# Turning three of four units of attention probabilities by 32x32 squares on VectorE and DMA, in a two-layer transformer kernel

## The chip, the cores and the metric

One Trainium2 chip, 8 cores, each with 8 of the 64 sequences; the cores don't talk to each other. The time is device microseconds of the slowest core, median of the runs shown.

## The reference

Two layers, each: layer norm, self-attention, residual; layer norm, attention to a context of 77 rows, residual; layer norm, a gated feed-forward, residual. Rows are 128 per sequence and 128 wide, 16 heads of 64, all in fp32:

```python
q, k, v = heads(ln(x) @ Wq), heads(c @ Wk), heads(c @ Wv)      # c: ln(x), then the context
attn = softmax(einsum('bhid,bhjd->bhij', q, k) * DH ** -0.5)
x = einsum('bhij,bhjd->bhid', attn, v).reshape(B, N, 1024) @ Wo + bo + x
a, gate = split(ln(x) @ W1 + b1)                               # 2 x 512
x = a * gelu(gate) @ W2 + b2 + x
```

## The kernel before

**Units and steps.** A core has 8 batches (sequences) per attention. A unit is four heads of one batch, so a batch has 4 units (q, or u, from 0 to 3) and an attention 32; a layer is 64 units and a closing part for the feed-forward. Every engine runs the same loop over steps, and step S makes the scores of unit S. The unit's other work follows at fixed lags: its exponentials one step later (EXP_LAG), its transpose three steps later (T_LAG), the weighing of the values four steps after the batch's last unit was scored (PV_LAG), the projection by Wo five steps after (Y_LAG), and in cross-attention its second half in the step after that (`in_two_steps`, line 199). The lags stand in line 31.

**A unit's path.** TensorE makes scores in one of two banks by three fp32r matmuls, high and low parts (`make_scores`, `three`, lines 560 to 562). VectorE takes the negated maximum (line 977), ScalarE four exponentials with their sums (line 835), VectorE the reciprocals (line 1001), POOL multiplies the probabilities by them (line 547). Then the probabilities are turned, keys onto partitions, in one of two ways. By TensorE: four transposes into a bank (`turn_probs`, line 695), which ScalarE copies to `pt` (line 846). By squares: VectorE turns each 32x32 block where it stands into `sq` (`turn_squares`, line 955), one DMA stores `sq` to an HBM scratch (`turns`, line 435), and one DMA for each 32 keys, four in self-attention, three in cross-attention, loads it with the blocks in place to `pt_sq` (line 441); both are issued by SP, in `move_squares`, which waits for each of them in turn. Of each batch one unit (BY_SQUARES, line 19) goes by squares and three (BY_PE) by TensorE. `weigh_values` (lines 698 to 718) multiplies 16 heads with the values, half 0 (units 0 and 1) and half 1 (units 2 and 3) into two banks, which ScalarE and VectorE copy to `ot` (line 394); `project` (line 728) multiplies by Wo into a part of the first of these banks, and VectorE adds the residual (line 928).

**Items.** Between the units TensorE makes items: products of a head's query and key weights (p), of these with the keys (w, from which the scores are made), the values (v), transposed normalized rows (x), and the feed-forward's (a). Each is written to one of three banks in a ring, then copied: a w by ScalarE (high part, line 809) and VectorE (low part, line 886), a v by VectorE (line 895), an x by VectorE (line 902), ScalarE (line 814) and again VectorE (line 919). `Plan` (lines 74 to 187) says by hand which item is made in which step: for self-attention a count of w items for each of the 8 steps of a group of two batches (line 119), for cross-attention a list of steps (`CROSS_W_AT`, line 49), for values one or two steps after the batch's first unit (line 141). In a step TensorE makes the scores, the step's first item, a turn, a weighing, a projection, the other items, and last the x items that aren't marked `first`.

**Order on VectorE.** In a step (lines 970 to 1036): maximum, low part of the first item, low part of rows, reciprocal, turn by squares, copy of half 1 of the weighing, other items, residual and statistics. VectorE, SP and POOL each run their instructions in order. POOL also splits weights (line 538), adds biases (line 514) and makes inverse deviations (line 505). SP's queue holds the loads of weights as well, issued at fixed steps (lines 446 to 471).

Of the kernel before, what the change touches and what calls it, by code (L numbers as in the profile page):

```python
# [12 lines left out]
P = 128  # L13
# [5 lines left out]
BY_SQUARES = 1  # L19
BY_PE = UPB - BY_SQUARES  # L20
LAYERS = 2
# [9 lines left out]
EXP_LAG, T_LAG, PV_LAG, Y_LAG = 1, 3, 4, 5  # L31
# [17 lines left out]
CROSS_W_AT = ([-7] + 4 * [-6] + [-4] + 3 * [-3] + 3 * [-2] + 2 * [-1] + 2 * [1],  # L49
              [2, 3, 4, 4, 5, 5, 6, 7, 8, 8, 9, 9, 10, 11, 12, 13])  # L50
# [23 lines left out]
class Plan:  # L74
# [13 lines left out]
    def __init__(self):  # L88
# [10 lines left out]
        for L in range(LAYERS):  # L99
# [12 lines left out]
            for g in range(1, SELF.groups):  # L112
                if (L, g) == (0, 1):

                    self.rows(base, L, 0, g, moments=-6, norm=-2)
                else:
                    self.rows(base + (g - 1) * U, L, 0, g)
                a = 0
                for s, count in enumerate((0, 0, 3, 1, 0, 1, 2, 1)):
# [18 lines left out]
            for n in range(2):  # L138
                for b in range(B):
                    for half in range(2):  # L140
                        late = 1 if n else half if b % 2 else 0
                        self.put(base + n * UNITS + b * UPB + 1 + late, ("v", L, n, b, half))
# [56 lines left out]
def in_two_steps(n, b):  # L199

    return n == 1 and b < B - 1
# [23 lines left out]
def block_kernel(nc, x_in, ctx_in, wqk, wv, wo, bo, par, w1, w2, turns, out):  # L225
# [20 lines left out]
    with ctx:  # L246
# [39 lines left out]
        sq = sb("sq", [P, SQUARES, BY_SQUARES * HG, SQUARE])  # L286
        pt_sq = sb("pt_sq", [P, SQUARES, BY_SQUARES * HG, SQUARE])
# [43 lines left out]
        turned, pt_s, squares_turned, stored, moved = sem("turned"), sem("pt_s"), sem("squares_turned"), sem("stored"), sem("moved")  # L331
# [26 lines left out]
        def wait_probs_free(engine, k):  # L358

            if k % UPB < BY_SQUARES:  # L360
                engine.wait_ge(squares_turned, k // UPB * BY_SQUARES + k % UPB + 1)
            else:
                engine.wait_ge(turned, turned_by_pe(k))

# [33 lines left out]
        def _(sp):  # L398
# [29 lines left out]
            def move_squares(L, n, b):  # L428

                ab = att_batch(L, n, b)  # L430
                sp.wait_ge(squares_turned, (ab + 1) * BY_SQUARES)
                squares = PHASES[n].squares
                if ab:
                    sp.wait_ge(moved, moved_by(ab - 1))
                sp.dma_start(turns[:, 0:squares], sq[:, 0:squares].rearrange("p j h c -> p j (h c)")).then_inc(stored, 16)
                sp.wait_ge(stored, 16 * (ab + 1))
                if ab:
                    sp.wait_ge(pv, 2 * ab)
                for j in range(squares):
                    rows = min(SQUARE, (PHASES[n].J - j * SQUARE + 15) // 16 * 16)  # L440
# [652 lines left out]
```

## Time and profile before

| | us |
|---|---|
| median of 3 runs (434.72 to 436.71) | 435.17 |
| the profiled execution, own time | 434.61 |
| its span, slowest core (others from 431.4) | 432.8 |
| busy: TensorE, its weight loads | 420.8, 377.8 |
| busy: ScalarE, VectorE, POOL | 333.0, 313.7, 171.1 |
| granted clock of TensorE, mean of each core | 0.999 to 1.000 |
| HBM read, written (one core) | 17.42 MB, 7.86 MB |

Busy time is the union of an engine's instructions. TensorE's matmuls overlap, each shown to its end, so the durations of single ones add up to more than the engine's time. A row of a group ends with the idle time of the engine just before its instructions and the releaser, what ended that idle time. The chain of waits is followed back from the last instruction, and its pieces are stretches of time that don't overlap.

### The profile page before, as it was taken

The page shows a single profiled execution, that of the slowest core. Times are in us where ns is not written, and L with a number is a line of the kernel's source. Part 1 is how long each engine was busy: PE and PEld are TensorE (multiplying, and loading weights), DVE is VectorE, ACT ScalarE, POOL GpSimd, SP SyncE. Part 2 cuts the span into 40 slices and gives each one's busy share as a digit, 9 for nine tenths or more (in the row PEclk, how much of TensorE's full clock was granted, in tenths as well). Part 3 has the DMA queues.
Part 4 walks back from the last instruction along what each step waited for, and adds up shares of the span by engine and source line. Part 5 has one row for each costly group of instructions (what it writes and reads, how often), then busy time and mean ns, then how long its engine had stood idle before and what let it go on. Part 6 is the DMA issues. An engine that isn't in the chain of part 4 may idle for free.

```text
span 432.8 us, 10613 instructions; the slowest of 8 cores (431.4 to 432.8 us)
## 1 busy us (share of the span) xinstructions
PE 420.8 (97%) x3574; PEld 377.8 (87%) x3574; DVE 313.7 (72%) x780; ACT 333.0 (77%) x1343; POOL 171.1 (40%) x220
## 2 busy tenths in 40 slices
PE   7989999999999999999999999999999999999997
PEld 7878888888997998888988889898899898898897
DVE  2978777797767866865779876869776777676554
ACT  2787887888887888886367978788898788889722
POOL 2546553424232754531222546434433332635220
PEclk9999999999999999999999999999999999999999
DMA  7932011110410134110022111110131111111101
GB/s 194 243 116 63 32 27 48 50 52 29 142 46 17 41 95 144 39 53 17 0 86 87 48 51 51 48 48 28 27 97 51 35 35 37 35 52 50 35 3 48
DMA packets 24374, 25.98 MB, mean 60 GB/s; under 512 B 3648, under 2 KB 19520, under 8 KB 24320
## 3 DMA queue, kind: packets, MB, share of 16 engines
q1 hardware_dynamic: 24320, 25.30, 19.7%
q8 instruction: 29, 0.48, 0.5%
q14 instruction: 25, 0.20, 0.2%
HBM read 17.42 MB, written 7.86 MB: 58 GB/s over the span
## 4 chain that ended last, share of the span: by engine, by line
PE 86%; DVE 5%; DMA 3%; ACT 3%; issue 1%; SPq 1%; POOL 1%; DVEq 0%
PE ot_ps L716 14%; PE ot_ps L728 13%; PE it_ps L560 9%; PE tr_ps L695 9%; PE it_ps L562 8%; PE it_ps L561 8%; PE sc_ps L560 7%; PE sc_ps L561 6%; PE sc_ps L562 6%; PE tr_ps L743 2%; DMA x<-in_x 2%; PE ot_ps L743 2%; PE it_ps L618 1%; ACT probs L835 1%; PE it_ps L580 1%
## 5 line engine op out<-in xcount | busy, mean ns | idle before, releaser
L547 POOL TENSOR_TENSOR probs<-probs,rrec 128x308 f32<-128x308 f32 (+1 forms) x128 | 111.5, 871 | 193.6 <-DVE rrec L1001 193.3
L835 ACT ACTIVATE probs<-sc_ps,nmax 128x128 f32<-128x128 f32 (+1 forms) x512 | 170.8, 355 | 2.5 <-DVE nmax L977 2.1
L835 ACT ACTIVATION_READ_ACCUMULATOR probs<-sc_ps,nmax 128x1 f32 x512 | 109.4, 214 | 0.0
L886 DVE TENSOR_TENSOR w_lo<-it_ps,w_hi 128x312 fp32r<-128x312 f32 (+1 forms) x128 | 73.7, 583 | 34.0 <-ACT w_hi L809 32.6
L809 ACT CAST w_hi<-it_ps 128x312 fp32r<-128x312 f32 (+1 forms) x128 | 64.8, 510 | 29.4 <-PE it_ps L562 26.4
L977 DVE TENSOR_REDUCE nmax<-sc_ps 128x4 f32<-128x308 f32 (+1 forms) x128 | 73.3, 573 | 10.2 <-PE sc_ps L562 9.5
L846 ACT COPY pt<-tr_ps 128x512 f32<-128x512 f32 (+1 forms) x96 | 56.9, 593 | 18.3 <-PE tr_ps L695 17.3
L728 PE MATMUL ot_ps<-wo_sb,ot 128*128 128x128 f32 x512 | 64.7, 275 | 0.0
L728 PEld LDWEIGHTS ot_ps<-wo_sb,ot 128*128 128x128 f32 x512 | 60.8, 192 | 0.0
L695 PE MATMUL tr_ps<-ident,probs 128*128 128x128 f32 (+1 forms) x384 | 57.7, 272 | 0.0
L560 PE MATMUL sc_ps<-w_hi,xt_hi 128*128 128x312 f32 (+1 forms) x128 | 51.5, 402 | 2.3 <-ACT probs L835 2.3
L695 PEld LDWEIGHTS tr_ps<-ident,probs 128*128 128x128 f32 (+1 forms) x384 | 47.7, 143 | 4.9
L716 PE MATMUL ot_ps<-pt,v_sb 128*64 128x128 f32 (+1 forms) x768 | 47.4, 273 | 0.0
L895 DVE COPY v_sb<-it_ps 128x512 f32<-128x512 f32 (+1 forms) x64 | 42.7, 677 | 4.7 <-PE it_ps L562 3.3
L561 PE MATMUL sc_ps<-w_lo,xt_hi 128*128 128x312 f32 (+1 forms) x128 | 45.0, 351 | 0.0
L562 PE MATMUL sc_ps<-w_hi,xt_lo 128*128 128x312 f32 (+1 forms) x128 | 44.8, 350 | 0.0
L716 PEld LDWEIGHTS ot_ps<-pt,v_sb 128*64 128x64 f32 (+1 forms) x768 | 43.1, 137 | 0.0
L560 PE MATMUL it_ps<-xt_hi,a_hi 128*128 128x256 f32 x128 | 38.0, 297 | 2.1 <-DVE xt_lo L919 1.4
L562 PE MATMUL it_ps<-xt_hi,a_lo 128*128 128x256 f32 x128 | 36.1, 282 | 0.0
L561 PE MATMUL it_ps<-xt_lo,a_hi 128*128 128x256 f32 x128 | 36.0, 282 | 0.0
L560 PEld LDWEIGHTS sc_ps<-w_hi,xt_hi 128*128 128x128 f32 x128 | 24.1, 189 | 9.7 <-ACT probs L835 3.7
L394 ACT COPY ot<-ot_ps 128x512 f32<-128x512 f32 x32 | 18.7, 585 | 14.7 <-PE ot_ps L716 14.7
(100 smaller groups left out, 772.7 us busy)
## 6 DMA issues: line engine op xcount, KB each, us to landing
pt_sq<-turns SPq DMA_DIRECT2D x96, 64.0 KB, 2.0
turns<-sq SPq DMA_DIRECT2D x16, 256.0 KB, 2.0
turns<-sq SPq DMA_DIRECT2D x16, 192.0 KB, 1.9
raw<-in_wqk SPq DMA_DIRECT2D x4, 512.0 KB, 5.8
wo_sb<-in_wo SPq DMA_DIRECT2D x4, 512.0 KB, 8.0
raw<-in_wqk SPq DMA_DIRECT2D x4, 448.0 KB, 8.8
hid<-in_wv SPq DMA_DIRECT2D x2, 512.0 KB, 6.8
raw<-in_w SPq DMA_DIRECT2D x2, 512.0 KB, 4.6
```

What stands on the lines that cost most here:

```text
L547: nc.gpsimd.tensor_tensor(pr, pr, rrec[:, k % PRING, :].unsqueeze(2).to_broadcast([P, HG, J]), ALU.mult).then_inc(probs_normed, 1)
L560: nc.tensor.matmul(out_, l_hi, r_hi, start=True, stop=False)
L561: nc.tensor.matmul(out_, l_hi, r_lo, start=False, stop=False)
L562: return nc.tensor.matmul(out_, l_lo, r_hi, start=False, stop=True)
L695: ins = nc.tensor.transpose(tr_ps[0:J, t * P:(t + 1) * P], probs[:, k % PRING, t, 0:J], ident[:])
L716: ins = nc.tensor.matmul(ot_ps[half][DH * (h % 2):DH * (h % 2) + DH, col:col + P], v_sb[0:J, ab % VRING, h * DH:(h + 1) * DH], turned_h, s ...
L728: ins = nc.tensor.matmul(y_ps[:, 0:P], ot[:, half, ch, :], wo_sb[:, n, c, :], start=(c == 0), stop=(c == CHUNKS - 1))
L809: nc.scalar.copy(w_hi[:, w_slot(g), cols], src[:, 0:ph.HI * ph.GJ]).then_inc(item_hi_s, 1)
L835: ins = nc.scalar.activation(probs[:, k % PRING, t, 0:ph.J], sc_ps[k % 2][:, t * ph.JP:t * ph.JP + ph.J], ACT.Exp, bias=nmax[:, k % PRING, ...
L846: nc.scalar.copy(pt[0:J, q - BY_SQUARES, :], tr_ps[0:J, :]).then_inc(pt_s, 1)
L886: nc.vector.tensor_tensor(w_lo[:, w_slot(g), cols], src[:, 0:ph.HI * ph.GJ], w_hi[:, w_slot(g), cols].bitcast(F32), ALU.subtract).then_inc ...
L977: nc.vector.tensor_reduce(nmax[:, k % PRING, :], sc_ps[k % 2][:, 0:HG * ph.JP].rearrange("p (h j) -> p h j", h=HG)[:, :, 0:ph.J], AX.X, AL ...
```

## The change

BY_SQUARES goes from 1 to 3: units 0, 1 and 2 of each batch are turned by squares, unit 3 by TensorE. The turn by squares comes two steps behind the scores (SQUARES_LAG) instead of three, and on VectorE ahead of the low part of the step's first item, or behind it if that item is x. `sq` becomes a ring of two units; the scratch and `pt_sq` hold one unit for each q. SP stores a unit when it is turned, and loads the unit before it then; unit 2's load follows its own store. The weighing waits for the loads of units 0 and 1 ahead of its first half and of unit 2 ahead of its second. The rows of self-attention groups are the first item of their step. All batches but the last of an attention are projected in two steps. The w and v items are put in other steps. The diff is cut to its core; what is left out are the semaphores' and buffers' declarations and the helper that numbers the squares.

```diff
@@ -16,8 +16,9 @@
...
 UPB = HEADS // HG
-BY_SQUARES = 1
+BY_SQUARES = 3
 BY_PE = UPB - BY_SQUARES
+SQ_RING = 2
 LAYERS = 2
...
@@ -28,7 +29,7 @@
...
 
-EXP_LAG, T_LAG, PV_LAG, Y_LAG = 1, 3, 4, 5
+EXP_LAG, SQUARES_LAG, T_LAG, PV_LAG, Y_LAG = 1, 2, 3, 4, 5
 
...
@@ -46,8 +47,8 @@
...
 FF_RESIDUAL_AT = {CLOSING: (0, 1), CLOSING + 1: (2, 3), CLOSING + 3: (4, 5), CLOSING + 5: (6, 7)}
-CROSS_W_AT = ([-7] + 4 * [-6] + [-4] + 3 * [-3] + 3 * [-2] + 2 * [-1] + 2 * [1],
-              [2, 3, 4, 4, 5, 5, 6, 7, 8, 8, 9, 9, 10, 11, 12, 13])
+CROSS_W_AT = (2 * [-7] + 4 * [-6] + 2 * [-4] + 3 * [-3] + 3 * [-2] + 2 * [1],
+              [2, 4, 5, 5, 6, 6, 8, 9, 9, 10, 10, 12, 13, 13, 14, 17])
 PERIOD = max(FF_Y_AT)
...
@@ -114,9 +115,9 @@
...
                 else:
-                    self.rows(base + (g - 1) * U, L, 0, g)
+                    self.rows(base + (g - 1) * U, L, 0, g, first=True)
                 a = 0
-                for s, count in enumerate((0, 0, 3, 1, 0, 1, 2, 1)):
+                for s, count in enumerate((0, 1, 2, 1, 1, 1, 1, 1)):
                     for _ in range(count):
...
@@ -138,8 +139,7 @@
...
                     for half in range(2):
-                        late = 1 if n else half if b % 2 else 0
-                        self.put(base + n * UNITS + b * UPB + 1 + late, ("v", L, n, b, half))
+                        self.put(base + n * UNITS + b * UPB + (2 * half if n else half + 1 if b % 2 else 0), ("v", L, n, b, half))
 
...
@@ -198,7 +198,7 @@
...
 
-    return n == 1 and b < B - 1
+    return b < B - 1
 
...
@@ -425,21 +430,24 @@
...
             load_wo(0, 1)
-            def move_squares(L, n, b):
-
-                ab = att_batch(L, n, b)
-                sp.wait_ge(squares_turned, (ab + 1) * BY_SQUARES)
-                squares = PHASES[n].squares
-                if ab:
-                    sp.wait_ge(moved, moved_by(ab - 1))
-                sp.dma_start(turns[:, 0:squares], sq[:, 0:squares].rearrange("p j h c -> p j (h c)")).then_inc(stored, 16)
-                sp.wait_ge(stored, 16 * (ab + 1))
-                if ab:
-                    sp.wait_ge(pv, 2 * ab)
+            def store_squares(L, n, b, q, k):
+
+                squares, m = PHASES[n].squares, squares_no(k)
+                sp.wait_ge(squares_turned, m + 1)
+                if k >= UPB:
+                    sp.wait_ge(moved[q], moved_by(k // UPB - 1))
+                sp.dma_start(turns[q, :, 0:squares], sq[:, m % SQ_RING, 0:squares]).then_inc(stored[q], 16)
+
+            def fetch_squares(L, n, b, q, k):
+
+                squares, j_rows = PHASES[n].squares, PHASES[n].J
+                sp.wait_ge(stored[q], 16 * (k // UPB + 1))
+                if k >= UPB:
+                    sp.wait_ge(pv, 2 * att_batch(L, n, b))
                 for j in range(squares):
-                    rows = min(SQUARE, (PHASES[n].J - j * SQUARE + 15) // 16 * 16)
-                    sp.dma_start(pt_sq[j * SQUARE:j * SQUARE + rows].rearrange("c i h x -> c i (h x)"),
-                                 turns[:, j].rearrange("(i c) x -> c i x", i=SQUARES)[0:rows]).then_inc(moved, 16)
+                    rows = min(SQUARE, (j_rows - j * SQUARE + 15) // 16 * 16)
+                    sp.dma_start(pt_sq[j * SQUARE:j * SQUARE + rows, q],
+                                 turns[q, :, j].rearrange("(i c) x -> c i x", i=SQUARES)[0:rows]).then_inc(moved[q], 16)
 
...
@@ -469,9 +477,14 @@
...
                         load_raw(L + 1, 0, 1)
-                unit = unit_at(S - T_LAG)
-                if unit and unit[3] == BY_SQUARES - 1:
-                    move_squares(*unit[:3])
+                unit = unit_at(S - SQUARES_LAG)
+                if unit and unit[3] < BY_SQUARES:
+                    L, n, b, q, k = unit
+                    store_squares(*unit)
+                    if q:
+                        fetch_squares(L, n, b, q - 1, k - 1)
+                    if q == BY_SQUARES - 1:
+                        fetch_squares(*unit)
             STORES = (FG, B - 2, B)
...
@@ -708,11 +721,12 @@
...
                 for half in range(2):
-                    if half == 0:
-                        pe.wait_ge(moved, moved_by(ab))
+                    for u in (2 * half, 2 * half + 1):
+                        if u < BY_SQUARES:
+                            pe.wait_ge(moved[u], moved_by(ab))
                     for h in range(half * HEADS // 2, (half + 1) * HEADS // 2):
                         u, t, col = h // HG, h % HG, h % (HEADS // 2) // 2 * P
-                        turned_h = pt_sq[0:J, :, h, :] if u < BY_SQUARES else pt[0:J, u - BY_SQUARES, t * P:(t + 1) * P]
+                        turned_h = pt_sq[0:J, u, :, t * SQUARE:(t + 1) * SQUARE] if u < BY_SQUARES else pt[0:J, u - BY_SQUARES, t * P:(t + 1) * P]
                         ins = nc.tensor.matmul(ot_ps[half][DH * (h % 2):DH * (h % 2) + DH, col:col + P],
...
@@ -948,11 +962,12 @@
...
 
-                ab, squares = att_batch(L, n, b), PHASES[n].squares
+                squares, m = PHASES[n].squares, squares_no(k)
                 dve.wait_ge(probs_normed, k + 1)
-                if q == 0 and ab:
-                    dve.wait_ge(stored, 16 * ab)
-                nc.vector.transpose(sq[:, 0:squares, HG * q:HG * (q + 1), :].rearrange("p j t c -> p t j c"),
+                if m >= SQ_RING:
+                    before, times = (m - SQ_RING) % BY_SQUARES, (m - SQ_RING) // BY_SQUARES + 1
+                    dve.wait_ge(stored[before], 16 * times)
+                nc.vector.transpose(sq[:, m % SQ_RING, 0:squares].rearrange("p j (t c) -> p t j c", c=SQUARE),
                                     probs[:, k % PRING, :, 0:squares * SQUARE].rearrange("p t (j c) -> p t j c", c=SQUARE)
...
@@ -979,8 +994,15 @@
...
                     norm_rows(X)
+                squares = unit_at(S - SQUARES_LAG)
+                squares = squares if squares and squares[3] < BY_SQUARES else None
+                if squares and not any(it[0] == "x" for it in plan.first.get(S, ())):
+                    turn_squares(*squares)
+                    squares = None
                 for it in plan.first.get(S, ()):
                     item_lo(it)
+                if squares:
+                    turn_squares(*squares)
                 def ff_residuals(L, rows):
...
@@ -999,9 +1021,6 @@
...
                     nc.vector.reciprocal(rrec[:, k % PRING, :], rsum[:, k % PRING, :]).then_inc(recips, 1)
-                unit = unit_at(S - T_LAG)
-                if unit and unit[3] < BY_SQUARES:
-                    turn_squares(*unit)
                 unit = unit_at(S - PV_LAG)
...
```

## Rows read from the trace of the kernel before

**Rows 1.** The page: span, and busy us (share of the span) by engine.
```profile
span 432.8 us, 10613 instructions; the slowest of 8 cores (431.4 to 432.8 us)
...
PE 420.8 (97%) x3574; PEld 377.8 (87%) x3574; DVE 313.7 (72%) x780; ACT 333.0 (77%) x1343; POOL 171.1 (40%) x220
```

**Rows 2.** The page: the chain that ended last, by engine and by line.
```profile
PE 86%; DVE 5%; DMA 3%; ACT 3%; issue 1%; SPq 1%; POOL 1%; DVEq 0%
PE ot_ps L716 14%; PE ot_ps L728 13%; PE it_ps L560 9%; PE tr_ps L695 9%; PE it_ps L562 8%; PE it_ps L561 8%; PE sc_ps L560 7%; PE sc_ps L561 6%; PE sc_ps L562 6%; PE tr_ps L743 2%; DMA x<-in_x 2%; PE ot_ps L743 2%; PE it_ps L618 1%; ACT probs L835 1%; PE it_ps L580 1%
```

**Rows 3.** The chain in order of time, 160 to 170 us: start, us, what.
```profile
160.00 0.34 PE sc_ps L560
...
160.63 0.44 PE tr_ps L695 x4
161.07 0.89 PE ot_ps L728 x8
...
162.40 0.44 PE tr_ps L695 x4
...
164.17 0.23 PE it_ps L560
...
166.43 1.90 PE ot_ps L716 x32
```

**Rows 4.** The same chain, 37 to 63 us, self-attention.
```profile
52.47 0.44 PE tr_ps L695 x4
...
58.41 0.12 PE it_ps L561
```

**Rows 5.** Groups by line, shapes apart: count, busy us, mean ns, idle before.
```profile
L846 ACT COPY pt<-tr_ps 128x512 f32<-128x512 f32 x48 | 28.7, 598 | 9.3 <-PE tr_ps L695 9.1
...
L955 DVE STREAM_TRANSPOSE sq<-probs 128x512 f32<-128x512 f32 x16 | 10.9, 681 | 0.0
...
L955 DVE STREAM_TRANSPOSE sq<-probs 128x384 f32<-128x384 f32 x16 | 8.9, 554 | 0.0
```

**Rows 6.** Windows: length, then busy of PE, PEld, DVE, ACT, POOL; clock, DMA.
```profile
42.00:67.00 25.00, 24.86 (x208) 22.21 (x208) 18.84 (x44) 20.88 (x84) 13.91 (x16) 1.00 0.15 42
...
160.00:168.30 8.30, 8.30 (x80) 7.47 (x79) 5.30 (x14) 7.17 (x38) 5.28 (x8) 1.00 0.47 138
```

**Rows 7.** Timeline of VectorE, 56 to 72 us: start, us, instruction, idle before.
```profile
59.31 0.69 DVE L886 TENSOR_TENSOR w_lo<-it_ps,w_hi 128x512 fp32r<-128x512 f32 x1 [0.60 <-ACT w_hi L809]
59.92 0.17 DVE L1001 RECIPROCAL rrec<-rsum 128x4 f32<-128x4 f32 x1
...
63.61 0.68 DVE L955 STREAM_TRANSPOSE sq<-probs 128x512 f32<-128x512 f32 x1
64.21 0.65 DVE L394 COPY ot<-ot_ps 128x512 f32<-128x512 f32 x1
```

**Rows 8.** Timeline of POOL, 40 to 72 us.
```profile
60.17 1.04 POOL L547 TENSOR_TENSOR probs<-probs,rrec 128x512 f32<-128x512 f32 x1 [1.51 <-DVE rrec L1001]
```

**Rows 9.** Timeline of SP, 20 to 75 us: one batch of self-attention.
```profile
52.20 0.34 SPq L435 DMA_DIRECT2D turns<-sq  x1
54.23 1.73 SPq L441 DMA_DIRECT2D pt_sq<-turns  x4
```

**Rows 10.** Timeline of SP, 158 to 200 us: one batch of cross-attention.
```profile
159.53 0.34 SPq L435 DMA_DIRECT2D turns<-sq  x1
161.41 1.27 SPq L441 DMA_DIRECT2D pt_sq<-turns  x3
```

**Rows 11.** The tile pt_sq: idle of its engine, and landing of its loads.
```profile
  issue: 4.8, 21
...
DMA to landing us min/median/max: 1.8/2.0/4.2
```

**Rows 12.** Timeline of VectorE, 160 to 162 us.
```profile
160.67 0.48 DVE L977 TENSOR_REDUCE nmax<-sc_ps 128x4 f32<-128x308 f32 x1
```

**Rows 13.** Who waited for whom: us in total, times, longest.
```profile
PE sc_ps L560 <- ACT probs L835: 2.3, 4, 0.7
```

More of the change, by code:

```diff
@@ L285, in block_kernel @@
         pt = sb("pt", [P, BY_PE, HG * P])
-        sq = sb("sq", [P, SQUARES, BY_SQUARES * HG, SQUARE])
-        pt_sq = sb("pt_sq", [P, SQUARES, BY_SQUARES * HG, SQUARE])
+        sq = sb("sq", [P, SQ_RING, SQUARES, HG * SQUARE])
+        pt_sq = sb("pt_sq", [P, BY_SQUARES, SQUARES, HG * SQUARE])
         ot = sb("ot", [P, 2, CHUNKS // 2, P])
@@ L330, in block_kernel @@
         scores, nmax_s, exps, recips, probs_normed = sem("scores"), sem("nmax_s"), sem("exps"), sem("recips"), sem("probs_normed")
-        turned, pt_s, squares_turned, stored, moved = sem("turned"), sem("pt_s"), sem("squares_turned"), sem("stored"), sem("moved")
+        turned, pt_s, squares_turned = sem("turned"), sem("pt_s"), sem("squares_turned")
+        stored, moved = ([sem(f"{what}{i}") for i in range(BY_SQUARES)] for what in ("stored", "moved"))
         pv, y_half = sem("pv"), sem("y_half")
@@ L360, in wait_probs_free, with squares_no @@
             if k % UPB < BY_SQUARES:
-                engine.wait_ge(squares_turned, k // UPB * BY_SQUARES + k % UPB + 1)
+                engine.wait_ge(squares_turned, squares_no(k) + 1)
             else:
                 engine.wait_ge(turned, turned_by_pe(k))
+        def squares_no(k):
+            return k // UPB * BY_SQUARES + k % UPB
         def moved_by(ab):
@@ L1086 @@
     aps = {k: nc.dram_tensor("in_" + k, v.shape, mybir.dt.from_np(v.dtype), kind="ExternalInput").ap() for k, v in maps[0].items()}
-    turns = nc.dram_tensor("turns", (P, SQUARES, BY_SQUARES * HG * SQUARE), F32, kind="Internal").ap()
+    turns = nc.dram_tensor("turns", (BY_SQUARES, P, SQUARES, HG * SQUARE), F32, kind="Internal").ap()
     y = nc.dram_tensor("out_y", maps[0]["x"].shape, F32, kind="ExternalOutput").ap()
```

## The prediction

> **What bounds the kernel now.** I read the page's busy shares first: TensorE is busy 420.8 of 432.8 us, so it idles 12 us in all [rows 1]. A busy TensorE need not be the bound, so the chain of waits comes second: 86% of it lies on TensorE, VectorE has 5%, ScalarE and the DMA 3% each, and the probability transposes (L695) alone have 9% [rows 2]. Third, the chain in order of time through one batch of late cross-attention: nothing but TensorE, step after step, 8.33 us from the scores at 160.00 to the end of the weighing at 168.33. The four transposes of one unit stand in it with 0.44 us, a half projection with 0.89, one V product of three with 3 x 0.23, the weighing of 16 heads with 1.90 [rows 3]. Self-attention reads the same: a turn is 0.44 us there too, and a w product of two heads is six matmuls of 0.12 [rows 4]. So a unit that TensorE need not turn is worth 0.44 us while TensorE stays the bound; that is the next start less its own, not the 0.60 us of busy time, as matmuls overlap.
>
> **What is taken away.** 2 of 4 units in each of 32 batches go from TensorE to VectorE: 64 x 0.44 = 28.2 us off TensorE. ScalarE loses 64 copies of about 0.6 us [rows 5]; it had slack (20.88 of 25.00 us in one self-attention group) and gives no time of its own [rows 6]. In the first batch of each layer TensorE is not what ends the steps (below), so its 4 units count nothing: -26.4 us.
>
> **What VectorE gets.** 64 more 32x32-block transposes, 0.68 us each in self-attention and 0.55 in cross [rows 5]; the next VectorE instruction starts 0.60 us after one (63.61 to 64.21) [rows 7]. In a self-attention group of 8 steps VectorE is busy 18.84 of 25.00 us [rows 6]; four more turns make 21.24, in a group that TensorE would do in 25.00 - 4 x 0.44 = 23.24. 2.0 us of idle are left of 6.16. VectorE runs in order, so what matters is whether its waits can be filled. The commonest is for ScalarE's rounded w, 0.60 us between the maximum and w_lo [rows 7], and the change puts the turn exactly there, so it costs the chain nothing; in a step with rows it goes between the rows and their low part, where the same kind of wait is. If that cover goes (the probabilities aren't normalized yet), it costs up to 0.60 us. Since it now comes two steps behind the scores, the normalization must be finished one step after it began: POOL's multiply takes 1.04 us and starts 0.25 us after the reciprocal (59.92 to 60.17) [rows 8], and the next maximum is over later than that in steps of 2.9 us; in the two short ones of a group (scores 0.69, half a projection 0.89, one w product 0.72: 2.3 us) I expect a few tenths. Bounds for all 8 groups: 0, and 1.0 us each if only half of the idle is filled (21.24 + 3.08 = 24.3). I take 0.3 x 8 = +2.4 us, nearer the low end because the gap and the turn have the same size. In a late cross batch VectorE is busy 5.30 of 8.30 us [rows 6]; two turns of 0.55 make 6.4 of 7.4, which fits.
>
> A rule speaks against this step. The Trainium skill (VectorE: DVE Perf Modes, The three transpose paths) gives 311 ns for a 128x128 on VectorE in blocks and advises TensorE for a full one (its section Rules for kernel authors). Four at that figure would be an estimated 1.24 us a unit, and the sum would then be VectorE at some 393 us busy and no gain worth having; the row here is 0.68 us for four, so the measurement decides, and the sum goes by it.
>
> **What the DMAs get.** Each squares unit makes one store and three or four loads on SP's queue: ten more of them in a self batch and eight in a cross batch, 288 in the run. Each load holds SP 0.43 us (1.27 for 3, 1.73 for 4), so SP needs 3 x 0.34 + 3 x 1.27 = 4.8 us of a 7.4 us cross batch and 6.2 of an 11.6 us self batch: it fits [rows 9, 10]. Weight loads that share the queue are issued many steps ahead. The trip from turned to landed is what can be late. In self-attention it is 2.03 (52.20 to 54.23) + 1.30 (fourth issue) + 2.0 = 5.3 us [rows 9, 11]; the last squares unit is turned some 2.6 us into its step (an estimate: scores 0.69 and their drain, maximum, rows, then the turn's 0.60) and its half of the weighing comes 3 steps of 2.9 and 1.8 us later, 10.5: 2.6 us to spare, cost 0. In late cross-attention, by the prices of rows 3: the step of the turn is 0.63 + 0.69 + 0.89 = 2.21, the next 0.44 + 0.89 = 1.33, the next 0.44 + 0.69 + 0.44 = 1.57, then 0.44 + 0.95 to the second half: 6.50 us. The turn ends at 160.67 + 0.48 + 0.55 - 160.00 = 1.70 [rows 3, 12], the trip is 1.88 + 0.85 + 2.0 = 4.73 [rows 10, 11]: 6.43. The margin is 0.1 us, and a load for the unit before now lies beside the store. Three batches of each layer have neither w products nor feed-forward work in these steps. Bounds: 0 and 2.1 us each (a load that takes the longest landing seen, 4.2 us [rows 11]); I take 0.4 x 6 = +2.4 us.
>
> **Waits added on TensorE.** Three counters instead of one stand before the weighing, one of them between its halves, 64 waits more. Before the weighing's squares the weight load sits 4.8 us in 21 places with nothing but issuing [rows 11], 0.23 each; the chain gives issuing 1% in all, so most is under running matmuls. Bounds 0 and 32 x 0.23 = 7.4; I take 0.05 x 32 = +1.6 us. The projection in two steps keeps its 2 x 0.89; V and w products only change places; rows first costs TensorE its same transposes. All at 0, hidden by nothing but unchanged in number.
>
> **First batches.** Scores waited for the exponentials 2.3 us in 4 places, two in each layer's first steps [rows 13]. The w products are spread evenly now, and the u1 and u2 turns are gone: steps end on ScalarE. I take back 1.0 of the 2.3; none if the last unit's squares, turned a step later than the only one was, land late.
>
> **Sum:** 434.6 (the profiled execution's own time; its span is 432.8, and the median of the runs shown, 435.17, is 0.1% above) - 26.4 + 2.4 + 2.4 + 1.6 - 1.0 = 413.6 us.
>
> **Rivals.**
> (1) The trips lengthen. Traffic of the turns triples and a store runs beside a load. For: the longest landing was 4.2 against a median of 2.0 [rows 11]. Against: it was a single load just after the initial ones. If every load took 4.2, late cross would lose 2.1 x 6 = 12.6, the 8 cross batches with w products (four in a batch, each three matmuls of the scores' 312 columns, 0.44; about 1.3 us of them in these steps) 0.8 x 8 = 6.4, self-attention still nothing: 413.6 - 2.4 + 19.0 = 430 us. The Trainium skill has such a rule (DMA: Bandwidth & Descriptors, Latency and other measured facts): HBM's access latency is 0.2 us on average and 2 us at high load, and makes most of a DMA's fixed cost. The trace bears it out where the weights load, not yet at the level of this traffic.
> (2) Slower: VectorE sets the pace in self-attention. Its in-order waits aren't filled, because the turn finds its probabilities not normalized and waits for POOL where it should have used ScalarE's gap. Place: the maximum-to-w_lo gap of each step. Price: all 6.16 us of idle stay and 2.4 are added, 27.4 instead of 25.0 us a group, +19.2 over 8; cross gains 32 x 0.44 = 14.1: 434.6 + 5.1 = 440 us. It decides from 5.5 of the 6.16 us kept (3.76 us is where the gain of a group is gone, 1.76 more eats cross). Against: only 0.6-us pieces of POOL lateness are in sight.
> (3) Nothing comes of it: the freed time becomes waiting for ScalarE's exponentials, two banks of scores deep. About 434 us. Against: ScalarE is busy 20.88 of 25.00 and loses 2.4 more [rows 5, 6].
>
> **Numbers.** Forecast 0.73, (1) or a good part of it 0.15, (2) 0.07, (3) 0.05. About 0.5% is what a measurement of this kernel can tell from no change. All of the forecast and (1) is faster by more: 0.88; (3) is split between no change and slightly faster: same 0.04, faster 0.89; slower 0.07. Low end: every addition at 0 and the first batches' 2.3 back gives 434.6 - 26.4 - 2.3 = 405.9, and the four uncounted units 404. High end: 8 groups at 1.0, landings at half of (1), gives 413.6 + 5.6 + 7 = 426; with (2) and (3) outside, 404 to 426.
>
> **What would show it.** Right: L695's transposes x128 instead of x384 and their share of the chain near 3%; 96 block transposes at 0.68 and 0.55 us; VectorE busy near 350 us, over 80%; the chain still above 75% TensorE; weighing waits for loads of some tenths, in late cross alone. Wrong: idle of TensorE in self-attention behind VectorE (w_lo, v) or a group length near 25 us; VectorE waiting for POOL's probabilities tens of times; waits for the squares of over 1 us in every cross batch; block transposes or multiplies longer than now, when both run at once.

## The result, and the profile after

The changed kernel takes 452.26 us (median of 4 runs, 451.12 to 453.88) where the kernel before takes 434.95: ratio 1.0393, interval 1.035 to 1.0437. It is slower by 17.3 us; 413.6 was forecast. TensorE did lose the turns, and yet its share of the span fell from 97 to 92%. In some executions of a kernel the cores of one die show a lower clock and take longer; the times and ratios below leave those executions out.

The page of the changed kernel: span, busy time, TensorE's granted clock in 40 slices, and the chain by engine.

```profile
span 450.4 us, 10453 instructions; the slowest of 8 cores (439.7 to 450.4 us)
...
PE 414.8 (92%) x3318; PEld 366.1 (81%) x3318; DVE 347.1 (77%) x844; ACT 299.6 (67%) x1279; POOL 171.1 (38%) x220
...
PEclk9999999999995979699998999999999969998999
...
PE 59%; DVE 12%; DMA 12%; SPq 6%; issue 5%; POOL 4%; ACT 2%; POOLq 0%; DVEq 0%
```

Beside [rows 1, 2] three things stand out. TensorE idles 35.6 us instead of 12. The chain, 86% TensorE before, is 59%: 18% are now DMA and SP's queue, 12% VectorE. And the clock line, at 9 or more in every slice before, now has 5, 7, 6, 8, 6 and 8 in places. TensorE's busy time fell by only 6.0 us; a busy microsecond isn't always the same work.

The chain of waits of the changed kernel, in order of time, through the first cross-attention, 126 to 215 us:

```profile
131.54 1.03 POOL rstd L518
132.67 0.55 DVE xn L981
133.24 0.83 DVE xn L981 x3
134.40 0.56 DVE sq L970
135.38 0.86 PE it_ps L631 x4
137.02 3.61 PE ot_ps L730 x32
...
155.07 4.20 DMA turns<-sq
...
160.10 2.84 DMA pt_sq<-turns
162.99 1.97 PE ot_ps L730 x16
...
174.83 4.84 DMA turns<-sq
...
180.51 2.41 DMA pt_sq<-turns
183.06 3.51 PE ot_ps L730 x32
```

Two stores of squares take 4.20 and 4.84 us where 1.88 was reckoned with [rows 10], and nothing else is on the chain meanwhile. Just ahead of the rows' transposes at 135.38 stands a turn by squares on VectorE (134.40), between the normalizing and w_lo. And the weighings at 137.02 and 183.06 take 3.61 and 3.51 us for the 32 matmuls that took 1.90 [rows 3]. Why, the windows over the six stretches of the lowest clock show (us from and to, length, then busy time and count of PE, PEld, DVE, ACT and POOL, the granted clock, DMA share, GB/s):

```profile
135.70:145.90 10.20, 10.20 (x59) 9.10 (x57) 5.59 (x13) 4.13 (x21) 3.47 (x5) 0.50 0.29 94
163.00:169.80 6.80, 6.80 (x34) 6.00 (x35) 2.43 (x5) 1.34 (x9) 2.19 (x5) 0.50 0.33 100
183.50:190.30 6.80, 6.80 (x42) 5.68 (x39) 3.62 (x8) 3.62 (x18) 0.70 (x1) 0.50 0.25 79
361.00:367.80 6.80, 6.80 (x46) 6.39 (x42) 4.11 (x10) 3.99 (x19) 1.40 (x3) 0.50 0.26 85
405.40:408.80 3.40, 3.40 (x15) 2.93 (x14) 2.86 (x6) 1.85 (x9) 0.35 (x1) 0.50 0.44 123
238.10:241.50 3.40, 3.40 (x14) 3.01 (x13) 2.34 (x5) 2.59 (x10) 0.00 (x0) 0.50 0.00 0
```

TensorE is busy in all of them, at a granted clock of 0.50, which is 1.2 instead of 2.4 GHz. Together 37.4 us; as the weighing's two durations show, about half of it, 18.7 us, is lost. Busy time hides this: 414.8 - 18.7 = 396 us is what the matmuls would take at full clock (an estimate), 25 less than before, where 64 x 0.44 = 28 was forecast. The mean clock of this core, 0.958 over 450.4 us, gives the same loss: 18.9 us. By the Trainium skill (TensorE: Matmul & The Clock Gate, HAM oscillation — how this bites in real kernels) the penalty is time at the low clock x (1 - 1.2/2.4), the same half; the trace agrees.

What comes ahead of such a stretch, in the timeline of TensorE of the changed kernel (the bracket is idle time and who ended it):

```profile
135.38 0.86 PE L631 MATMUL it_ps<-ident,xn 128*128 128x128 f32 x4 [2.00 <-DVE w_lo L900]
...
162.99 1.12 PE L730 MATMUL ot_ps<-pt_sq,v_sb 77*64 77x128 f32 x8 [1.84 <-DMA pt_sq<-turns]
```

After 2.00 us of idle at 133.4 and 1.84 at 161.1 the clock is down, some 0.3 and 0.0 us after TensorE resumed. Not every such wait has a fall behind it, as the experiments show. The waits of the changed kernel, us in total, times, longest:

```profile
PE ot_ps L730 <- DMA pt_sq<-turns: 13.2, 12, 2.1
...
DVE sq L970 <- POOL probs L560: 6.7, 13, 1.3
...
PE it_ps L631 <- DVE xn L981: 5.6, 5, 1.9
...
PE it_ps L631 <- DVE w_lo L900: 4.0, 2, 2.0
```

The first row is the landings that were to cost 2.4 us. The third is new: rows marked first, for which TensorE now waits 1.2 us at 39.7 while VectorE still normalizes. The fourth, 1.9 in 2 places before, is the rows of the second cross group. In the window of one self-attention group (41 to 66, 23.73 of 25.00 us TensorE, 22.52 VectorE) the idle time is one such wait for rows, 1.26 us, ending at 65.24.

The moves themselves, in the tile view of `pt_sq` in the changed kernel:

```profile
DMA to landing us min/median/max: 1.8/2.2/5.4
```

The median hardly moved from 2.0 [rows 11], and for the stores (tile `sq`) it is 2.1, the longest 5.3; a few are two and a half times as long. Of the two stores of the chain, one came 0.5 us behind the issue of a weight load (154.54), the other 1.7 us behind the first of two (173.17). SP's timeline at another such place:

```profile
104.71 0.43 SPq L469 DMA_DIRECT2D raw<-in_w  x1
105.19 0.43 SPq L409 DMA_DIRECT2D hid<-in_wv  x1
105.71 0.38 SPq L439 DMA_DIRECT2D turns<-sq  x1
106.19 6.10 SPq L449 DMA_DIRECT2D pt_sq<-turns  x7
```

The seven loads that the window holds keep SP for 6.10 us instead of 7 x 0.43 = 3.0: between them it waits for the store.

### The profile page after: what moved, and what is told of

It reads as the page before. It is cut to its first block, busy times and chain, and to the rows that moved or that the text cites. A ratio compares the mean times of both kernels' runs of the same rounds, so it can differ in the third digit from the quotient of the medians.

```text
span 450.4 us, 10453 instructions; the slowest of 8 cores (439.7 to 450.4 us)
## 1 busy us (share of the span) xinstructions
PE 414.8 (92%) x3318; PEld 366.1 (81%) x3318; DVE 347.1 (77%) x844; ACT 299.6 (67%) x1279; POOL 171.1 (38%) x220
## 4 chain that ended last, share of the span: by engine, by line
PE 59%; DVE 12%; DMA 12%; SPq 6%; issue 5%; POOL 4%; ACT 2%; POOLq 0%; DVEq 0%
PE ot_ps L730 12%; PE ot_ps L742 10%; PE it_ps L573 6%; DMA turns<-sq 6%; DMA pt_sq<-turns 6%; PE it_ps L575 6%; PE it_ps L574 5%; SPq L449 5%; PE sc_ps L573 4%; PE sc_ps L574 4%; PE sc_ps L575 4%; DVE w_lo L900 3%; DVE sq L970 2%; POOL probs L560 2%; PE it_ps L631 2%
## 5 line engine op out<-in xcount | busy, mean ns | idle before, releaser
L900 DVE TENSOR_TENSOR w_lo<-it_ps,w_hi 128x312 fp32r<-128x312 f32 (+1 forms) x128 | 72.4, 571 | 20.6 <-ACT w_hi L823 19.6
L742 PE MATMUL ot_ps<-wo_sb,ot 128*128 128x128 f32 x512 | 70.6, 285 | 0.0
L742 PEld LDWEIGHTS ot_ps<-wo_sb,ot 128*128 128x128 f32 x512 | 68.1, 201 | 2.2 <-issue 0.5
L730 PE MATMUL ot_ps<-pt_sq,v_sb 128*64 128x128 f32 (+1 forms) x768 | 54.7, 291 | 14.6 <-DMA pt_sq<-turns 13.2
L970 DVE STREAM_TRANSPOSE sq<-probs 128x512 f32<-128x512 f32 (+1 forms) x96 | 61.1, 637 | 7.5 <-POOL probs L560 6.7
L730 PEld LDWEIGHTS ot_ps<-pt_sq,v_sb 128*64 128x64 f32 (+1 forms) x768 | 44.2, 144 | 24.0 <-DMA pt_sq<-turns 10.2
L573 PE MATMUL sc_ps<-w_hi,xt_hi 128*128 128x312 f32 (+1 forms) x128 | 53.5, 418 | 1.8 <-ACT probs L849 1.7
L574 PE MATMUL sc_ps<-w_lo,xt_hi 128*128 128x312 f32 (+1 forms) x128 | 46.2, 361 | 0.0
L399 DVE COPY ot<-ot_ps 128x512 f32<-128x512 f32 x32 | 21.9, 686 | 20.0 <-PE ot_ps L730 19.8
L399 ACT COPY ot<-ot_ps 128x512 f32<-128x512 f32 x32 | 18.7, 585 | 18.9 <-PE ot_ps L730 18.9
L573 PEld LDWEIGHTS it_ps<-xt_hi,a_hi 128*128 128x128 f32 x128 | 24.4, 190 | 4.8 <-DVE w_lo L900 1.8
```

What stands on the lines that cost most here:

```text
L573: nc.tensor.matmul(out_, l_hi, r_hi, start=True, stop=False)
L574: nc.tensor.matmul(out_, l_hi, r_lo, start=False, stop=False)
L730: ins = nc.tensor.matmul(ot_ps[half][DH * (h % 2):DH * (h % 2) + DH, col:col + P], v_sb[0:J, ab % VRING, h * DH:(h + 1) * DH], turned_h, s ...
L742: ins = nc.tensor.matmul(y_ps[:, 0:P], ot[:, half, ch, :], wo_sb[:, n, c, :], start=(c == 0), stop=(c == CHUNKS - 1))
L900: nc.vector.tensor_tensor(w_lo[:, w_slot(g), cols], src[:, 0:ph.HI * ph.GJ], w_hi[:, w_slot(g), cols].bitcast(F32), ALU.subtract).then_inc ...
L970: nc.vector.transpose(sq[:, m % SQ_RING, 0:squares].rearrange("p j (t c) -> p t j c", c=SQUARE), probs[:, k % PRING, :, 0:squares * SQUARE ...
```

## The experiments

Ratios are to the kernel before, run on the same chip. The first four take the change apart. "Plan" is all of it but the two more units by squares. So the new place of the turn, two steps behind the scores and on VectorE ahead of w_lo, is in a3 as well as in a4.

**a3, the plan alone.**
```diff
-BY_SQUARES = 3
+BY_SQUARES = 1
```


> The changed kernel with BY_SQUARES 1: plan, order, two-step projection and lag as changed, one unit by squares as before. If the plan's part of the loss is rows first and the cross items (2.0 instead of 0.96 us before the second cross group's rows, and the clock with it): slower than before by 5 to 9 us, 441 to 444. If the plan is harmless and all of the loss is the squares: 434 to 436.


451.85 us, ratio 1.0384 (1.034 to 1.0428). The part that the prediction put "at 0" costs nearly all that the whole change does (a3 also moves the turn of its one unit). Its waits on TensorE:

```profile
PE it_ps L631 <- DVE xn L981: 5.3, 5, 1.9
...
PE it_ps L631 <- DVE w_lo L900: 3.4, 2, 1.7
PE it_ps L573 <- DVE w_lo L900: 2.8, 5, 0.7
```

**a4, the squares alone:** three units by squares two steps behind the scores, all of the plan as before.
```diff
-self.rows(base + (g - 1) * U, L, 0, g, first=True)
+self.rows(base + (g - 1) * U, L, 0, g)
-return b < B - 1
+return n == 1 and b < B - 1
```
(and the counts of w items, `CROSS_W_AT` and the V steps of before)


> The changed kernel with the plan of before (rows last, w and v items, projection in one step in self-attention), three units by squares two steps behind. If the loss is in the plan: near the forecast, 415 to 425. If it is in the squares' landings and the clock falls that they cause: over 440, with TensorE waiting over 10 us for the squares.


436.6 us, ratio 1.0021 (0.9987 to 1.0054): no change. The two parts add up within the noise: +17 and +2 beside +17.3 for both.

**a2, rows late in the whole change.** The changed kernel with the self-attention rows last in their step, and the w and V items of self-attention as before.


> The changed kernel with self-attention's rows last in their step again, and its w and v items where they were before (rows first needs the others moved). Theory C (rows first makes TensorE wait for the normalization, 1.2 us a group and 1.9 at layer 1's second group): waits before the rows' transposes fall from 5 to under 1 us and the fall of the clock at 238 us goes: 444 to 447. Rival (rows first is harmless, the turns' landings set everything): no change, 452 within 1.


442.8 us, ratio 1.0175 (1.0117 to 1.0233): some 9.5 us of the change go, and the waits for normalized rows fall from 5.6 to 0.3 us.

**a1, TensorE kept busy over the gaps.** Fifteen matmuls nobody reads are put ahead of rows that TensorE waits for.
```diff
+if plan.groups[X][:3] in ((0, 1, 4), (1, 1, 4), (1, 0, 2)):
+    for i in range(15):
+        nc.tensor.matmul(dst[:, 0:P], ident_r[:], ident_r[:], start=True, stop=True)
 pe.wait_ge(normed_rows, X + 1)
```


> The changed kernel with 15 useless 128-column matmuls ahead of the wait for normalized rows at three places (rows of the second cross group in both layers, second self group of layer 1), where TensorE idled 1.9 to 2.0 us. Theory A (the granted clock is what the change lost: TensorE at 1.2 GHz for 3.4 to 10.2 us after each of its longest idle stretches): the falls after these three places go, some 20 of the 37 us at half speed, 8 to 10 us come back: about 443 us, mean clock 0.98 instead of 0.96. Theory B (the clock is incidental, waits alone cost): the gaps are only filled, the time stays at 452.


455.9 us (453.5 and 458.3), ratio 1.0477 (1.0391 to 1.0564): the 443 us expected did not come, and the run does not decide. At the second cross group the wait that lasts is for the item bank's reader, ahead of the filling, so the gap of 2.0 us stayed and only work was added. In the one place where it filled the gap (rows of the second self-attention group of the second layer), the fall behind it was gone, and from the same first matmul to the next scores the stretch took 12.67 instead of 13.81 us, too little to decide by.

**b1, no moves.** On a4: VectorE turns into a double buffer from which TensorE weighs at once; the blocks are turned but not put in their places, so the values are wrong and the work is the same.
```diff
-store_squares(*unit)
-fetch_squares(...)
-pe.wait_ge(moved[u], moved_by(ab))
+pe.wait_ge(squares_turned, ab * BY_SQUARES + u + 1)
```


> Squares alone (plan of before, three units by squares), with the stores and loads between VectorE's turn and the weighing left out: the 32x32 blocks are turned but not moved, so the weighing multiplies wrong blocks. Same matmuls, same VectorE, ScalarE and POOL work, no DMA trip. Theory (the landings hold TensorE, and the granted clock falls after these waits): TensorE's 13.7 us of waits for squares and all falls of the clock but those at the second cross group's rows go: 436.7 - 13.7 - 6 to 8 = 415 to 418, what the forecast's arithmetic of TensorE promised. Rival (VectorE and POOL in order set the pace): 425 or more with TensorE waiting for w_lo or for ScalarE instead.


416.28 us, ratio 0.9538 (0.9493 to 0.9583). Its page:

```profile
PE 397.6 (96%) x3318; PEld 352.5 (85%) x3318; DVE 343.1 (83%) x844; ACT 303.6 (73%) x1279; POOL 171.2 (41%) x220
...
PEclk9999999999999999999999999999999999999999
```

The forecast's sum less its landings is 434.6 - 26.4 + 2.4 + 1.6 - 1.0 = 411.2 us, so without moves it is 5 us too low. TensorE's busy time fell by 23.2 us, some 25 at full clock (this core's mean clock is 0.996), for 64 turns: 0.36 to 0.39 us each, not 0.44. Its idle time rose from 12.0 to 16.4 us; the largest part is scores waiting for exponentials, 4.9 us in 8 places where [rows 13] has 2.3. With VectorE 83% busy it is no slower, so VectorE doesn't set the pace. The moves cost 436.6 - 416.3 = 20.3 us.

**b2, weight loads in the middle of the run cut to 8 columns** (on a4; stale weights).


> Squares alone, with the weights that are loaded during the run for the feed-forward of both layers and for layer 1's self-attention cut to 8 columns each (the rest of these weights is stale). Theory (the long landings of squares, 4 to 5 us, come from these loads sharing the DMA engines): the waits for squares fall from 13.7 to 3 to 5 us, the longest landings to under 3 us, and the time by 10 to 14 us with the clock's falls, to 423 to 427. Rival (the waits come from SP's order and the trip's own length): waits stay over 10 us, 434 or more.


425.5 us, ratio 0.9742 (0.9672 to 0.9813). Half of those 20 us go with the bytes of weights beside the moves; TensorE's waits for squares fall from 13.6 to 5.2 us. What is left is not explained by large weight loads; the median landing is 2.4 us here, the longest 4.5.

**b3, stalls by themselves.** The kernel before, with four waits of about 2 us each for a small load, far apart.
```diff
+if S in STALLS:
+    pe.wait_ge(stall, 16 * (STALLS.index(S) + 1))
```


> The kernel before, with four artificial waits of TensorE, each for one small DMA that SP issues when the step's scores are done (about 2 us), in self- and late cross-attention of both layers. It measures the price of one idle stretch. If idle costs only itself: +8 us, clock 1.00, 442 to 443. If the granted clock falls after it as in the changed kernel (1.2 GHz for 3.4 to 10.2 us, half of it lost): +8 and 2 to 5 us more for each, 450 to 460, mean clock 0.95 to 0.98.


464.44 us, ratio 1.0641 (1.0571 to 1.0712). On core 7 the four stalls came out as 6.90, 2.17, 5.36 and 1.66 us (SP was late with two of them), 16 us together; the time grew by 29. This core's mean clock of 0.970 over 459.9 us makes 13.8 us lost (an estimate), which with the 16 covers the growth. The last stall, TensorE's timeline and the window behind it:

```profile
404.81 0.46 PE L566 MATMUL it_ps<-wv_hi,c_hi 96*77 96x512 f32 x1 [1.66 <-DMA spare<-in_x]
...
409.07 2.77 PE L722 MATMUL ot_ps<-pt,v_sb 77*64 77x128 f32 x24
```
```profile
406.00:416.00 10.00, 10.00 (x60) 8.89 (x58) 5.43 (x14) 5.06 (x23) 1.40 (x2) 0.50 0.12 36
```

1.66 us of waiting, and 10 us behind it ran at half clock (from 395 to 403 it was 1.00): some 5 us more. This shows the clock as a cost that follows a wait by itself, with nothing of the change in the kernel.

**b4, two units by squares** (a4 with `BY_SQUARES = 2`).


> The plan of before with two units by squares, two steps behind; TensorE keeps two turns. 32 x 0.44 = 14.1 us off TensorE instead of 28.2. If the landings' waits are set by the third unit, turned last and asked for in 5 to 8 us: few waits, clock near 1.00, 434.7 - 14.1 + 2 to 5 = 422 to 426, faster than three. If every trip is as late: 432 to 437.


430.89 us, ratio 0.9883 (0.9833 to 0.9932): 1.2% faster than before. One wait for squares is left, 2.9 us.

**c1 and c2, weight loads in pieces of 128 KB,** one a step or less, behind the squares' moves; c1 on a4, c2 on b4.
```diff
-    load_wo(L + 1, 0)
+if UNITS + 12 <= T < UNITS + 16 and L + 1 < LAYERS:
+    c = 2 * (T - UNITS - 12)
+    sp.dma_start(wo_sb[:, 0, c:c + 2]..., wo[L + 1, 0][:, c * P:(c + 2) * P]).then_inc(wo_in, 16)
```


> Three units by squares on the plan of before, with the weight loads in the middle of the run (W1, Wv, Wo and Wqk of the next layer) cut into pieces of 128 KB, one in each step or every second one, behind the squares' own moves. Theory A, the squares wait because a large weight load fills the queues ahead of them: about half of the way from 436.7 (whole loads) to 426.3 (weights' loads cut to 8 columns) comes back, 428 to 433 us, and the waits for squares fall from 13.7 to below 9 us. Rival: the bytes matter and not how they are cut, or the squares' own traffic lengthens them: 435 to 438 us, waits for squares as before.


435.21 us, ratio 0.9995 (0.9962 to 1.0028): the rival's case. The one long wait in self-attention (2.74 us) is gone and the longest landing of a load fell from 6.5 to 4.2 us, but the waits are still 12.5 us in 15 places. SP's timeline and TensorE's in one cross batch of c1:

```profile
158.38 0.37 SPq L442 DMA_DIRECT2D turns<-sq  x1
158.85 3.88 SPq L452 DMA_DIRECT2D pt_sq<-turns  x6
```
```profile
162.40 1.09 PE L743 MATMUL ot_ps<-pt_sq,v_sb 77*64 77x128 f32 x16 [1.15 <-DMA pt_sq<-turns]
164.61 0.77 PE L743 MATMUL ot_ps<-pt_sq,v_sb 77*64 77x128 f32 x8 [1.12 <-DMA pt_sq<-turns]
```

Both halves of the weighing wait. The first needs unit 1, whose loads are issued behind unit 2's store, so from 158.85; with three issues of 0.43 and a landing of 2.2 that is 162.3. The second needs unit 2: store at 158.38, last of six loads issued at 162.7, weighing at 164.61: 6.2 us, where the prediction had 4.73. A piece of weights issued at 157.85 lies ahead of that store. Behind these two waits of 1.15 and 1.12 us the clock is 0.50 from 165.0 to 168.4 (1.00 from 161 to 165).


> Two units by squares on the plan of before, weight loads in the same pieces. Theory A: the one long wait of 2.9 us and the fall of the clock behind it go, 426 to 430 us beside 430.9 with whole loads. Rival: nothing changes, 430 to 432 us.


427.2 us, ratio 0.9813 (0.9754 to 0.9871), with 0.9 us of waiting for squares left. It beats both kernels, the one before by 1.9%.

**d1, moves made but not waited for.** b1 with every store and load at its place, the loads into the half of the buffer that is not being weighed.


> Three units by squares on the plan of before. VectorE turns into a double buffer from which the weighing reads at once (in the wrong blocks, as in the kernel without moves); every store and load is still made at its place, the loads into the half of the buffer that isn't being weighed, and only VectorE's next turn there waits for them. Theory D, the moves cost only by TensorE waiting for the last of them: 415 to 420 us, as without moves (416.3). Rival, the traffic itself slows the work: 426 us or more.


424.94 us, ratio 0.9761 (0.9725 to 0.9797): neither theory's number. As in b1, the blocks that are weighed are not in their places. 11.6 of the 20.3 us are TensorE's waits with what follows from them. Of the other 8.7 the spans by core tell something:

```profile
core 0: 414.7 us, clock 0.996
...
core 6: 421.6 us, clock 0.984
core 7: 415.2 us, clock 1.000
```

Cores 0 and 7 are 0.7 and 2.3 us above their spans without moves. Core 6 waited on VectorE 4.0 us for moves of the batch before (longest 2.5), which held up the feed-forward's first rows by 2.9 us (TensorE resumes at 173.75), and the clock behind that was 0.62 from 174.0 to 180.8. So on core 6 most is lateness that finds another engine to stop; pure traffic costs at most 0.7 and 2.3 us on cores 0 and 7. For the others that split was not separated.

**c3, c4, d2: the plan's parts one by one,** on the kernel before, so with the turn by squares in its old place. c3 also has the V products of a group's first batch one step earlier.
```diff
# c3
-self.rows(base + (g - 1) * U, L, 0, g)
+self.rows(base + (g - 1) * U, L, 0, g, first=True)
-enumerate((0, 0, 3, 1, 0, 1, 2, 1))
+enumerate((0, 1, 2, 1, 1, 1, 1, 1))
# c4: CROSS_W_AT of the change, and
-late = 1 if n else ...
+late = 2 * half - 1 if n else ...
# d2
-return n == 1 and b < B - 1
+return b < B - 1
```


> The kernel before, one unit by squares, with the self-attention part of the new plan alone: rows first in their step, the new counts of w items, V products of the first batch of a group one step earlier. The whole plan with one unit by squares took 17 us more than before. Theory B, rows first leaves TensorE nothing to do until VectorE has normalized: 8 to 11 of these 17 us are here, 443 to 446 us, with waits for the normalized rows above 4 us. Rival: the cost is in the cross-attention part or the projection in two steps: below 438 us here.


442.51 us, ratio 1.016 (1.0109 to 1.0212).


> The kernel before with the cross-attention part of the new plan alone: the new steps of the w items, and the V products of one half in the batch's first step and of the other two steps later. Theory B: 4 to 7 of the 17 us, 439 to 442 us, from waits for item banks' readers and for ScalarE's copies of the turned probabilities, as the V product now comes ahead of the turn. Rival: the w steps are neutral and it stays within 1 us of 435.2.


439.03 us, ratio 1.0079 (1.0052 to 1.0106).


> The kernel before with one edit: the projection in two steps in self-attention too. If the costs of the plan's parts add up, the 17 us less 7.5 (self-attention part) and 3.5 to 4 (cross part) leave 5 to 6 here: 439 to 442 us. Rival: the two halves are neutral by themselves (434 to 436 us) and the rest is an interplay of the parts, such as the w items packed into steps that the projection had left short.


435.6 us, ratio 1.0017 (0.9998 to 1.0036). c3's and c4's waits that the kernel before has not:

```profile
PE it_ps L618 <- DVE xn L966: 5.3, 5, 1.9
```
```profile
PEld ot_ps L716 <- ACT pt L846: 4.9, 12, 0.5
```

In c3 the rows leave TensorE nothing to do while VectorE normalizes. In c4 the weight loads of the weighing wait for ScalarE's copy of the turned probabilities; that the V product, now ahead of the turn, makes both late is argued from the order, not tried. The two-step projection is free, as forecast.

**e1, e2, e3: the parts in pairs,** since 7.5 + 3.5 + 0.6 is 5 us short of 17. They too have the turn in its old place.


> The kernel before with the self-attention part of the plan and the two-step projection in self-attention; 443.1 us if the two only add (435.0 + 7.5 + 0.6). Theory E, the rows come first in a step while the projection's second half and its residual, which VectorE does ahead of nothing but the rows, come later: 446 to 448 us, with longer waits for the normalized rows or w. Rival: 442 to 444 us, they only add.


Ratio 1.0151 (1.0098 to 1.0203).


> The kernel before with the cross-attention part of the plan and the two-step projection; 439.6 us if they only add. Theory E: within 1 us of that. Rival, the second half lies in the steps of the early cross w items and the rows of the second cross group wait longer: 442 to 445 us.


437.28 us in the one run that counts, so no interval.


> The kernel before with both parts of the plan, the projection of before; 446.5 us if they only add, and the kernel with everything (451.9) is 5 above that. Theory E: 446 to 448 us. Rival, the two parts meet (they share the ring of item banks at the passage between the attentions): 450 us or more.


Ratio 1.0256 (1.0197 to 1.0315), 446.8 us. No pair exceeds its sum by more than the noise; the 5.5 us appear only in a3. But a3 differs from the pairs in two ways: it has all three parts, and it has the turn by squares two steps behind the scores and ahead of w_lo on VectorE. The rows of the second cross group tell which. First e3, core 5, TensorE and VectorE, then a3, core 7:

```profile
353.63 0.66 PE L618 MATMUL it_ps<-ident,xn 128*128 128x128 f32 x4 [1.24 <-DVE w_lo L886]
```
```profile
352.72 0.47 DVE L977 TENSOR_REDUCE nmax<-sc_ps 128x4 f32<-128x308 f32 x1
353.11 0.47 DVE L886 TENSOR_TENSOR w_lo<-it_ps,w_hi 128x312 fp32r<-128x312 f32 x1
```
```profile
357.40 0.66 PE L631 MATMUL it_ps<-ident,xn 128*128 128x128 f32 x4 [1.70 <-DVE w_lo L900]
```
```profile
356.03 0.46 DVE L992 TENSOR_REDUCE nmax<-sc_ps 128x4 f32<-128x308 f32 x1
356.42 0.56 DVE L970 STREAM_TRANSPOSE sq<-probs 128x384 f32<-128x384 f32 x1
356.91 0.43 DVE L900 TENSOR_TENSOR w_lo<-it_ps,w_hi 128x312 fp32r<-128x312 f32 x1
```
```profile
359.00:365.80 6.80, 6.80 (x45) 6.46 (x41) 2.89 (x8) 4.20 (x19) 1.90 (x3) 0.50 0.08 24
```

In e3 w_lo starts 0.39 us after the maximum; in a3 the turn stands between them, w_lo starts 0.88 us after it, and TensorE, which needs the bank that w_lo reads, waits 0.46 us longer. The other runs bear this out and clear the projection. The wait in this place is 0.96 us in the kernel before and 0.94 in d2; 1.24 in c4, e3 and also e2, which has the two-step projection; with the turn moved it is 1.42 in a4 and b1, which have the plan of before, and 1.70 in a3, in both layers. Two rows, of e2 and of b1, for both layers together:

```profile
PE it_ps L618 <- DVE w_lo L886: 2.5, 2, 1.2
```
```profile
PE it_ps L623 <- DVE w_lo L892: 2.8, 2, 1.4
```

In the second layer the wait of 1.70 us is followed by 6.8 us at half clock (3.4 lost) on seven of a3's eight cores; in the first layer the same 1.70 is followed by none, and core 5 of e3, with 1.24, has a mean clock of 1.000. TensorE's other waits for w_lo are 2.8 us in 5 places in a3 and 1.6 in 5 in e3; what of that is the turn and what the projection was not separated. This makes 0.9 + 3.4 + 1.2 = 5.5, all of what was missing; it was read from the traces, and no run moves the turn alone.

## Why the prediction was wrong

- **Turns off TensorE, -26.4 us: right in kind, 1 to 3 us too much.** In b1, with the turns gone and nothing waiting for moves, TensorE's busy time fell by 23.2 us, some 25 at full clock.
- **"V and w products only change places; rows first costs TensorE its same transposes. All at 0": the step that failed most.** It counted instructions and not who waits for them: c3 puts self-attention's part at 7.5 us and c4 the cross-attention part at 3.5 to 4, of the 17 us of a3. The rows' input comes from a chain (statistics, POOL's deviation at 131.54 for 1.03 us, normalizing for 1.38), so an earlier place has its price in a wait. The projection's own 0 was right (d2).
- **"The change puts the turn exactly there, so it costs the chain nothing": failed at the rows of the second cross group.** There VectorE comes from normalizing, ScalarE's w is rounded already, and there is no gap to fill: the turn delays w_lo by 0.49 us and TensorE by 0.46 (1.70 us in a3 beside 1.24 in e3, 1.42 in a4 beside 0.96), once in each layer. The 2.4 us that the prediction gave VectorE were all for self-attention. Most of the 5.5 us that a3 has over its parts lies here, with the half clock behind it.
- **Landings, +2.4 us: mis-sized.** The margin of 0.1 us in late cross-attention was rightly seen as thin, but waits for squares are 13.2 us. Three things were missed or mis-sized: the first half of the weighing needs unit 1, loaded only behind unit 2's store (c1); the trip is 6.2 us and not 4.73; and "Weight loads that share the queue are issued many steps ahead" looked at when they are needed, not at what they do to the next store (4.20 and 4.84 us instead of 1.88; b2 gives 11 us back).
- **The clock: no step at all.** Every wait was priced at its length. In the changed kernel 37.4 us run at half clock, 18.7 lost; b3 shows the same with stalls alone.
- **Rival 1, the trips lengthen (430 us):** right in kind for the squares' share, but it made every load 4.2 us, added no clock and knew nothing of the plan's cost. The Trainium skill (DMA: Bandwidth & Descriptors, Latency and other measured facts) has HBM's latency rise from 0.2 to 2 us at high load; here the median landing rose from 2.0 to 2.2 with three times the squares' traffic, and the longest from 4.2 to 5.4; with the weight loads cut, b2's longest is 4.5.
- **Rival 2, VectorE sets the pace (440 us):** the only one with the right sign, and that by luck. The gap ahead of w_lo, its place, did cost TensorE 0.46 us twice, but not for want of POOL, and not in self-attention. VectorE waits for POOL's probabilities 6.7 us in 13 places, but 4.7 in b1 too, which takes 416. Its 96 turns took 0.70 and 0.57 us, near the 0.68 and 0.55 used. The 311 ns that the prediction cites from the Trainium skill (VectorE: DVE Perf Modes, The three transpose paths) is for bf16; these blocks are fp32.
- **Added waits, +1.6, and first batches, -1.0:** too small to be told apart here. Scores wait for exponentials 1.7 us in 4 places in the changed kernel, 2.3 before; but without the plan the wait grows, to 4.9 us in 8 places in b1.

## What to carry to other kernels

A moved item is priced by the wait it meets in its new place, on the way in and out, not by its own time. An instruction put into another engine's gap is free only where that gap is open; look for the steps where the engine arrives late. On a kernel with TensorE at 97%, add to each new wait of over a microsecond the half-clock stretch that may follow it. When a hidden trip is made three times, write out the queue in order for every consumer and for the worst neighbour in it; here two units instead of three kept some 8 us of the 14.1 that their turns were to give (427.2 us with the weight loads cut up).

## What the runs showed of the hardware

Behind waits of 1.66 to 2.0 us, and once behind two of 1.15 and 1.12 us in close succession (162.40 and 164.61 in c1), TensorE ran at 1.2 GHz for 3.4 to 10.2 us. Other waits of that size had no such stretch behind them: 1.70 us in the first layer of a3 on all eight cores, 1.85 at 41.84 on its core 7, 2.12 on core 7 of d1 (mean clock 1.000). So what decides is not the length of one wait alone, and the runs do not show what does. A store of squares that takes 1.9 to 2.0 us in the kernel before took 4.20 us just behind one weight load of 512 KB and 4.84 behind two. One VectorE turn of four heads' blocks takes 0.70 us for 128x512 and 0.57 for 128x384.
